# First products on rounded weights, warm-ups in two parts, and the last root on ScalarE and VectorE

### Which function is being tuned?

```python
# x: [128 graphs, 128 nodes, 256], adj: [128, 128, 128], float32
x = _layernorm(x + _L0_gnn_ref(x, adj, W0))        # the front: degree-weighted neighbours
x = _layernorm(x + _L1_gnn_ref(x, adj, nodemask, Wqk, Wv))
x = _layernorm(x + _L2_gnn_ref(x, adj, W1, b1, gamma, beta, W2, b2))
x = _layernorm(x + _L3_gnn_ref(x, adj, Wv, bv, aw, ab, Wk, bk))   # its last layernorm is the end

def _L0_gnn_ref(x, adj, W):
    deg = jnp.sum(adj, axis=-1, keepdims=True)
    agg = jnp.einsum('bij,bjf->bif', adj, x) / jnp.maximum(deg, EPS)
    return jax.nn.relu(jnp.einsum('bnf,of->bno', jnp.concatenate([x, agg], axis=2), W))

def _layernorm(x, eps=1e-05):
    m, v = jnp.mean(x, -1, keepdims=True), jnp.var(x, -1, keepdims=True)
    return (x - m) / jnp.sqrt(v + eps)
```

### What does the change do?

The first pair's products neighbors:0 and self:0 are issued in another sequence: first the eight products on rounded weights, which wait only for the rounding, then the four on the weights' remainder. keep_warm is split in two parts of two multiplications each in place of six, the second of which waits for the first split of x. Ten moves are made in the orders of the first tasks. The last root is taken by a square root on ScalarE and a reciprocal on VectorE in place of an addition and a power on GpSimd; a small square root (ready_sqrt) stands earlier in ScalarE's order. Only the parts of the orders that differ are shown.

```diff
-KEEP_WARM = (6,)
+KEEP_WARM = (2, 2)
 PE_ORDER = """
-    mixer:0@0 keep_warm:0@1 neighbors:0@1 self:0@2 aggregate:0@3 neighbors:1@4 neighbors:2@5 neighbors:3@6 aggregate:1@7 aggregate:2@0
-    self:1@1 self:2@3 self:3@2 aggregate:3@4 ...
+    mixer:0@0 keep_warm:0@1 keep_warm:1@1 neighbors:0@1 self:0@2 neighbors:1@4 aggregate:0@3 neighbors:2@5 self:1@1
+    neighbors:3@6 aggregate:1@7 aggregate:2@0 self:2@3 self:3@2 aggregate:3@4 ...
 DVE_ORDER = """
-    count_edges:0 invert_count:0 split_first_b:0 split_first_a:0 make_dn:0 split_wb:0 sum_degree:0 split_wa:0
-    invert_degree:0 split_xwb:0 count_edges:1 add_x1:0 count_edges:2 count_edges:3 count_edges:4 split_xwb:1 split_xwb:2
+    count_edges:0 invert_count:0 split_first_b:0 split_first_a:0 split_wb:0 sum_degree:0 split_wa:0 invert_degree:0
+    split_xwb:0 make_dn:0 count_edges:1 add_x1:0 count_edges:2 count_edges:3 split_xwb:1 split_xwb:2 count_edges:4
...
-    sum_last:7 make_a:7 make_b:7"""
+    sum_last:7 root_last:7 make_a:7 make_b:7"""
 ACT_ORDER = """
-    round_adjT:0 scale_inc:0 round_first_b:0 round_first_a:0 copy_mixer:0 round_mixer:0 round_wb:0 round_wa:0 round_xT:1
-    round_xwb:0 round_xT:2 round_xT:3 scale_agg:0 round_adjT:1 round_adjT:2 round_xwb:1 round_adjT:3 round_adjT:4
-    round_xwb:2 relu_x1:0 round_wv:0 scale_inc:1 ...
+    round_adjT:0 scale_inc:0 round_first_b:0 round_first_a:0 round_wb:0 round_wa:0 copy_mixer:0 round_xT:1 round_xwb:0
+    round_xT:2 round_xT:3 scale_agg:0 round_adjT:1 round_adjT:2 round_xwb:1 round_adjT:3 round_xwb:2 round_adjT:4 relu_x1:0
+    round_wv:0 round_mixer:0 scale_inc:1 ...
...
-    ... copy_one:6 round_edgesT:7 round_hop:6 copy_one:7 make_out:4
-    copy_zero:6 round_hop_a:7 round_hop_b:7 copy_zero:7 make_out:5 make_out:6"""
+    ... copy_one:6 round_edgesT:7 ready_sqrt:7 round_hop:6 copy_one:7
+    make_out:4 copy_zero:6 round_hop_a:7 round_hop_b:7 copy_zero:7 make_out:5 sqrt_last:7 make_out:6"""
 POOL_ORDER = """
-    split_adjT:0 split_mixer:0 floor_degree:0 split_xT:1 split_xT:2 mask_adj:0 split_xT:3 split_adjT:1 split_adjT:2
-    split_adjT:3 split_adjT:4 split_wv:0 mask_adj:1 floor_degree:1 floor_degree:2 split_two:0 sum_x1:0 split_xT:4 split_xT:5
+    split_adjT:0 floor_degree:0 split_xT:1 split_xT:2 mask_adj:0 split_xT:3 split_adjT:1 split_adjT:2 split_adjT:3
+    split_adjT:4 split_wv:0 split_mixer:0 mask_adj:1 floor_degree:1 floor_degree:2 split_xT:4 sum_x1:0 split_xT:5 split_xT:6
+    split_two:0 ...
...
-    ... root_out:4 lower_hop:6 lower_hop_a:7 lower_hop_b:7 root_out:5 root_out:6 root_last:7"""
+    ... root_out:4 lower_hop:6 lower_hop_a:7 lower_hop_b:7 root_out:5 root_out:6"""
...
-            def root_last(t):
-                pool.wait_ge(S["sum_last"], count("sum_last", t.pair))
-                next_step(pool.tensor_tensor(variance_eps[:, N_OUT, t.pair], moments[:, N_OUT, t.pair, :, 1], eps_col[:], ALU.add))
-                pool.tensor_tensor(rstd[:, N_OUT, t.pair], variance_eps[:, N_OUT, t.pair], minus_half[:], ALU.pow).then_inc(S["root_last"], 1)
...
             def keep_warm(t):
+                if t.pair == 1:
+                    pe.wait_ge(S["split_first_a"], count("split_first_a", 0))
                 for _ in range(KEEP_WARM[t.pair]):
...
+            def first_product(bank, t, first, rounded, split):
+                pe.wait_ge(S[rounded], count(rounded, 0))
+                for b, rest in enumerate(("split_first_a", "split_first_b")):
+                    pe.wait_ge(S[rest], count(rest, 0))
+                    for c in range(FC):
+                        for n, nodes in enumerate((xT_hi, xT_lo)):
+                            pe.matmul(halves(bank)[:, b], of(nodes, t)[:, c, b], w0_hi[:, first + c, :], start=b == 0 and c == 0 and n == 0, stop=False,
+                                      skip_group_check=True)
+                pe.wait_ge(S[split], count(split, 0))
+                for b in range(PAIR):
+                    for c in range(FC):
+                        last = pe.matmul(halves(bank)[:, b], of(xT_hi, t)[:, c, b], w0_lo[:, first + c, :], start=False, stop=c == FC - 1,
+                                         skip_group_check=True)
+                return last
...
             def neighbors(t):
                 bank = take(t, "neighbors")
...
+                if t.pair == 0:
+                    last = first_product(bank, t, FC, "round_wb", "split_wb")
...
             def self_product(t):
...
                 if t.pair == 0:
...
+                    last = first_product(bank, t, 0, "round_wa", "split_wa")
...
+            def ready_sqrt(t):
+                act.wait_ge(zeroed, 13)
+                act.activation(sqrt_ready[:], eps_col[:, 0:1], ACT.Sqrt).then_inc(S["ready_sqrt"], 1)
+
+            def sqrt_last(t):
+                act.wait_ge(S["sum_last"], count("sum_last", t.pair))
+                act.activation(deviation[:], moments[:, N_OUT, t.pair, :, 1], ACT.Sqrt, bias=eps_col[:, 0:1]).then_inc(S["sqrt_last"], 1)
...
+            def root_last(t):
+                dve.wait_ge(S["sqrt_last"], count("sqrt_last", t.pair))
+                dve.reciprocal(rstd[:, N_OUT, t.pair], deviation[:]).then_inc(S["root_last"], 1)
```

More of the change, by code:

```diff
@@ L26 @@
 PE_ORDER = """
-    mixer:0@0 keep_warm:0@1 neighbors:0@1 self:0@2 aggregate:0@3 neighbors:1@4 neighbors:2@5 neighbors:3@6 aggregate:1@7 aggregate:2@0
-    self:1@1 self:2@3 self:3@2 aggregate:3@4 mixer:1@5 mixer:2@6 mixer:3@7 neighbors:4@1 neighbors:5@0 neighbors:6@3
-    aggregate:4@5 make_g:0@6 neighbors:7@1 flip_x1:0@7 aggregate:5@0 mixer:4@3 self:4@4 self:5@2 aggregate:6@5 mixer:5@6
-    keys:0@1 flip_x1:1@7 make_scores:0@3 weigh:0@4 mixer:6@6 mixer:7@1 keys:1@3 flip_x1:2@7 self:6@4 self:7@6 weigh:1@0
@@ new lines @@
+    neighbors:3@6 aggregate:1@7 aggregate:2@0 self:2@3 self:3@2 aggregate:3@4 mixer:1@5 mixer:2@6 mixer:3@7 neighbors:4@1
+    neighbors:5@0 neighbors:6@3 aggregate:4@5 make_g:0@6 neighbors:7@1 flip_x1:0@7 aggregate:5@0 mixer:4@3 self:4@4 self:5@2
+    aggregate:6@5 mixer:5@6 keys:0@1 flip_x1:1@7 make_scores:0@3 weigh:0@4 mixer:6@6 mixer:7@1 keys:1@3 flip_x1:2@7 self:6@4
+    self:7@6 weigh:1@0 aggregate:7@2 flip_x1:3@3 keys:2@1 spread:1@5 values:0@7 keys:3@4 gather_w:1@0 weigh:2@2 flip_x1:4@5
@@ new lines @@
+    values:1@3 flip_x1:5@1 weigh:3@6 keys:4@0 make_bias:0@7 values:2@4 weigh:4@2 keys:5@5 make_mean:0@3 spread:3@1 weigh:5@0
+    values:3@7 mix:0@6 mix:1@2 spread:5@5 values:4@3 gather_w:3@0 hidden_a:0@1 hidden_b:0@6 gather_w:5@5 hidden_b:1@2
+    flip_x1:6@0 hidden_a:1@1 flip_h_b:0@4 flip_h_a:0@5 flip_x1:7@6 values:5@7 keys:6@3 keys:7@0 flip_h_b:1@1 weigh:6@2
+    flip_h_a:1@6 mix:2@7 weigh:7@3 project:0@5 hidden_b:2@4 spread:7@0 mix:3@6 hidden_a:2@7 project:1@2 gather_w:7@3
+    convolve:0@1 hidden_b:3@5 hidden_a:3@0 flip_h_b:2@6 mix:4@7 mix:5@4 flip_h_a:2@1 values:6@3 flip_h_b:3@2 values:7@0
@@ L40 @@
+    convolve:1@5 project:2@6 flip_x3:0@7 flip_h_a:3@3 hidden_a:4@4 hop_two_a:0@1 hidden_a:5@0 mix:6@5 hidden_b:4@2
+    hidden_b:5@6 flip_x3:1@7 hidden_b:6@3 flip_h_a:4@4 flip_h_b:4@0 flip_h_b:5@5 hidden_a:6@2 hop_two_a:1@6 mix:7@7
+    convolve:2@4 flip_h_a:5@0 hop_two_b:0@2 hidden_a:7@5 hop_two_b:1@3 flip_h_a:6@7 flip_h_b:6@4 hidden_b:7@0 project:3@5
     spread_scores:0@7 flip_h_b:7@4 project:4@0 flip_h_a:7@7 spread_scores:1@1 project:5@2 convolve:3@3 convolve:4@6
@@ L81 @@
     sum_one:6 sum_out:5 invert_rows:7 stats_out:5 sum_one_a:7 sum_one_b:7 moments_out:5 sum_out:6 stats_out:6 moments_out:6
-    sum_last:7 make_a:7 make_b:7"""
+    sum_last:7 root_last:7 make_a:7 make_b:7"""
 ACT_ORDER = """
-    round_adjT:0 scale_inc:0 round_first_b:0 round_first_a:0 copy_mixer:0 round_mixer:0 round_wb:0 round_wa:0 round_xT:1
-    round_xwb:0 round_xT:2 round_xT:3 scale_agg:0 round_adjT:1 round_adjT:2 round_xwb:1 round_adjT:3 round_adjT:4
-    round_xwb:2 relu_x1:0 round_wv:0 scale_inc:1 scale_inc:2 scale_inc:3 round_two:0 round_xwb:3 scale_agg:1 scale_agg:2
@@ new lines @@
+    round_xT:2 round_xT:3 scale_agg:0 round_adjT:1 round_adjT:2 round_xwb:1 round_adjT:3 round_xwb:2 round_adjT:4 relu_x1:0
+    round_wv:0 round_mixer:0 scale_inc:1 scale_inc:2 scale_inc:3 round_two:0 round_xwb:3 scale_agg:1 round_xT:4 scale_agg:2
+    round_xT:5 round_xT:6 scale_inc:4 copy_mixer:1 round_mixer:1 copy_mixer:2 round_mixer:2 round_xwb:4 round_xT:7
+    copy_mixer:3 round_xwb:5 round_mixer:3 make_x1:0 round_xwb:6 round_adjT:5 relu_x1:1 relu_x1:2 scale_agg:3 round_g:0
+    scale_agg:4 copy_x1T:0 round_xwb:7 round_adjT:6 round_x1T:0 copy_mixer:4 relu_x1:3 scale_inc:5 scale_inc:6 make_x1:1
@@ new lines @@
+    round_adjT:7 scale_inc:7 copy_mixer:5 round_w1:0 copy_keys:0 round_x1T:1 copy_x1T:1 make_x1:2 copy_mixer:6 relu_x1:4
+    scale_agg:5 copy_mixer:7 copy_keys:1 copy_x1T:2 round_x1T:2 scale_agg:6 relu_x1:5 make_x1:3 relu_x1:6 round_wk:0
+    copy_x1T:3 round_x1T:3 scale_agg:7 exp_w:1 copy_keys:2 make_x1:4 prob_w:1 relu_x1:7 copy_w:1 make_x1:5 copy_keys:3
```

(49 more changed lines are left out.)

### Where does the old version spend its time?

One profiled execution on the slowest core, in us unless ns is written; L12 is line 12 of the kernel. 1 busy time (PEld: TensorE's weight loads), 2 busy tenths in 40 slices (PEclk: granted clock), 3 DMA queues, 4 the chain that ended last, 5 costly groups with the idle time before them and its releaser, 6 DMA issues.

```text
span 207.3 us, 4820 instructions; the slowest of 8 cores (204.6 to 207.3 us)
## 1 busy us (share of the span) xinstructions
PE 196.7 (95%) x1529; PEld 190.3 (92%) x1529; DVE 158.3 (76%) x525; ACT 147.8 (71%) x325; POOL 144.3 (70%) x259
## 2 busy tenths in 40 slices
PE   8499999999999999999999999999999999999970
PEld 8499999999999988998899889999999999999960
DVE  1347457887659599996799789995688986997993
ACT  4548989999992798755973985394448896767652
POOL 5178999999999989169493940187968395475762
PEclk9969999999999999999999999999999999999995
DMA  5898997768200000000000000001000023002014
GB/s 76 260 248 254 270 213 202 198 153 257 63 25 5 0 2 3 0 0 3 2 2 3 0 0 0 5 0 30 25 0 3 0 77 105 27 26 80 0 54 152
DMA packets 10261, 14.62 MB, mean 71 GB/s; under 512 B 1398, under 2 KB 5884, under 8 KB 10236
## 3 DMA queue, kind: packets, MB, share of 16 engines
q1 hardware_dynamic: 10236, 14.31, 24.6%
HBM read 12.21 MB, written 2.10 MB: 69 GB/s over the span
## 4 chain that ended last, share of the span: by engine, by line
PE 90%; DMA 4%; DVE 3%; SPq 0%; POOLq 0%; ACT 0%; issue 0%; DVEq 0%; POOL 0%
PE bank L833 24%; PE bank L834 24%; PE bank L835 24%; DMA units_middle<-in_w 4%; PE bank L954 4%; PE bank L995 3%; PE bank L853 3%; PE bank L1014 3%; PE bank L985 2%; PE bank L1064 1%; PE bank L863 1%; DVE bank L1607 0%; PE bank L872 0%; PE bank L883 0%; DVE bank L1624 0%; DVE stats L1421 0%
## 5 line engine op out<-in xcount | busy, mean ns | idle before, releaser
L833 PE MATMUL bank<-w_hi,units_split 128*128 128x256 f32 (+1 forms) x160 | 50.9, 318 | 2.9 <-DVE w_lo L1368 2.9
L835 PE MATMUL bank<-w_hi,units_split 128*128 128x256 f32 (+1 forms) x160 | 49.4, 309 | 0.0
L834 PE MATMUL bank<-w_lo,units_split 128*128 128x256 f32 (+1 forms) x160 | 49.3, 308 | 0.0
L833 PEld LDWEIGHTS bank<-w_hi,units_split 128*128 128x128 f32 x160 | 30.8, 192 | 4.1 <-DVE w_lo L1368 3.1
L835 PEld LDWEIGHTS bank<-w_hi,units_split 128*128 128x128 f32 x160 | 30.7, 192 | 1.4
L834 PEld LDWEIGHTS bank<-w_lo,units_split 128*128 128x128 f32 x160 | 30.8, 192 | 1.0
L760 POOL TENSOR_TENSOR rstd<-variance_eps,minus_half 128x2 f32<-128x2 f32 x39 | 27.1, 694 | 3.1
L1180 ACT ACTIVATE units_middle<-units_middle,offset,rstd 128x256 f32<-128x256 f32 x48 | 26.1, 594 | 3.3 <-POOL offset L763 3.0
L1406 DVE TENSOR_TENSOR units_split<-bank,units_split 128x512 fp32r<-128x512 f32 x32 | 21.7, 684 | 6.0 <-ACT units_split L1170 5.6
L1421 DVE BATCH_NORM_STATS2 stats<-units_middle 128x6 f32<-128x256 f32 x48 | 17.4, 410 | 2.7 <-POOL units_middle L780 2.7
L833 PE MATMUL bank<-wk_hi,units_split 128*128 128x256 f32 x64 | 18.4, 288 | 0.0
(11 more groups left out here) (186 smaller groups left out, 673.4 us busy)
## 6 DMA issues: line engine op xcount, KB each, us to landing
xT_in<-in_nodes_t SPq DMA_DIRECT2D x8, 256.0 KB, 8.5
x_in<-in_nodes SPq DMA_DIRECT2D x8, 256.0 KB, 3.8
out<-y_out SPq DMA_DIRECT2D x7, 256.0 KB, 2.0
adjT_in<-in_nodes_t SPq DMA_DIRECT2D x8, 128.0 KB, 6.7
adj_in<-in_nodes_t SPq DMA_DIRECT2D x8, 128.0 KB, 8.2
masks_in<-in_nodes SPq DMA_DIRECT2D x8, 128.0 KB, 5.6
adj_c<-in_nodes_t SPq DMA_DIRECT2D x8, 128.0 KB, 2.5
units_wide<-in_w SPq DMA_DIRECT2D x2, 512.0 KB, 3.8
```

The lines of the kernel that those rows point to most:

```text
L833: pe.matmul(dst, rows[0], columns[0], start=start, stop=False)
L834: pe.matmul(dst, rows[0], columns[1], start=False, stop=False)
L835: return pe.matmul(dst, rows[1], columns[0], start=False, stop=stop)
```

### What were the times without the change?

| what | value |
|---|---|
| time, median of 3 | 209.4 us (209.03 to 226.57) |
| the profiled execution: its time, span of its slowest core | 209.06 us, 207.3 us |
| TensorE busy | 196.7 us, 95% of the span |
| VectorE, ScalarE, GpSimd busy | 158.3, 147.8, 144.3 us |
| chain that ended last, share of TensorE | 90% |
| span and granted clock of cores 0 to 3 | 204.9 (0.989), 204.6 (0.994), 204.6 (0.994), 206.2 (0.982) |
| span and granted clock of cores 4 to 7 | 206.7 (0.981), 205.8 (0.991), 207.3 (0.981), 204.8 (0.995) |
| loads and stores | 14.62 MB, most of it in the first quarter of the span |

### What was expected?

TensorE was taken to bound the kernel. From 209.4 us, 0.7 came off for the earlier start and 1.5 for the kept clock, and 0.3 was added for the end: 207.5 us, range 206.0 to 209.2.

### What happened to the run time?

Slower: a run takes 1.5% more time than it did.

The changed kernel took 211.19 us (median of 7 executions, the lowest 210.6), the one before 208.47 us beside it (median of 7). The ratio is 1.0148, with a 95% interval of 1.0115 to 1.018: the change made the kernel about 3.1 us slower. The profiled execution took 210.61 us.

The account below looks back on a forecast made before the run.

Parts of the forecast that it names:

- the premise that TensorE hardly waits behind its first products: Whole kernel: TensorE hardly waits between its first and last products, so an earlier start is carried to the end.
- The start of the first products: Front, neighbors:0: eight of twelve products need no remainder and start about 0.7 us earlier; cores that kept their clock gain at most 0.7.
- The clock: Front, 12.0 to 15.5 us: a shorter pause lets the slowest core keep its clock, regaining about 1.5 us; chance 0.6.
- The end: Last stores: the square root delays make_out:6 and the store queued ahead of the last two, losing about 0.3 us.
- The wait for the root: End, VectorE: 1.08 us waiting for GpSimd's root becomes 0.55 with square root, reciprocal and two hand-overs.
- The new table's load: ScalarE, before the root: the load falls into an idle 1.12 us and costs nothing.
- The rival: Front: four warm-ups instead of six make the clock fall sooner on more cores, some 210.5 us; no separate chance given.

### Why was the prediction wrong?

The forecast was 207.5 us, within 206.0 to 209.2; the changed kernel took 211.19. The main cause of the slowdown is the ten moves in the orders, not the new products, the warm-ups or the root. With all moves undone and the rest of the change kept, the kernel ran at 0.9993 of the time before (0.9972 to 1.0014); with them it ran at 1.0148. The step that failed is the premise that TensorE hardly waits behind its first products, so that an earlier start is carried to the end. It put the moves at nothing, and they cost 2.5 us in the cores that kept their clock.

- **The start of the first products** was said to come 0.7 us earlier, since eight of twelve wait only for the rounded weights. That held: before, the first product started 1.41 to 1.50 us after the rounding of the weights had begun, and with the moves undone 0.66 to 0.68 us after it. But the gain that reaches the end is about 0.3 us, worked out: with the moves undone the cores that kept their clock took 204.9 us against 204.8, and the new end costs nearly 0.4. Where the rest of the 0.7 went was not taken apart.

- **The clock** was said to give back 1.5 us. This step failed by its base. In the profiled execution of before three of eight cores fell to the 1.2 GHz level near 11 us, and I took it for the usual case; the 209.4 us was a median of three executions, one of them of 226.57. Over the executions taken beside the experiments 16 of 312 cores of that kernel were fallen ones (the clock low for a stretch, the mean granted clock under 0.9865), and its medians were 208.47 us beside the changed kernel, 207.94 and 207.48 beside the experiments, so there was little to give back. With the moves undone, and four warm-ups in place of six, 1 of 104 cores fell in two runs, and none in the profiled executions. The Trainium skill, in "TensorE: Matmul & The Clock Gate", Part 1, gives 1.2 GHz for the cold state and 2.4 GHz for the warm one; the windows agree, the fallen stretch stands at 0.50 of full speed with 18 products in 3.4 us.

- **The moves** were not costed at all: this is the step whose lack decided the outcome. From 11 to 50 us GpSimd works nearly without a gap (0.2 to 1.2 us of waits in all on the cores before that kept their clock), and TensorE's products there need the remainders that it makes. In the changed order GpSimd takes split_xT:4, the remainder of the fifth pair's x, ahead of split_two:0 and sum_x1:0, two steps whose inputs are there. ScalarE rounds that x only at 22.2 us (22.17 on core 1 before, 22.21 on core 0 after), so GpSimd stood idle for 1.45 us. Putting these two steps back ahead, and nothing else, brought the ratio from 1.0148 to 1.0038 and the cores that kept their clock from 207.4 to 205.9 us.

- **The order on TensorE** was also passed over. neighbors:1, the second pair's product, now stands ahead of aggregate:0. On core 3 it asks for that pair's remainder at 10.9 us, when GpSimd hands it over at 11.7, so TensorE waits 0.9 us. ScalarE, which needs aggregate:0, stands idle for 1.71 us, and the rounding of adjT:1, the second pair's adjacency, behind it reaches GpSimd 0.6 us late. With aggregate:0 ahead again the cores that kept their clock took 206.4 in place of 207.4 us; with both orders put right, 205.3.

- **How the delay became a fall of the clock.** On core 3 GpSimd is late with what ScalarE needs to normalize x1, and ScalarE waits 0.36 us for it at 39.9 to 40.2. Behind that, in ScalarE's order, comes the copy of the first pair's keys (43.45 to 44.02), and weigh:0, the first pair's attention scores on TensorE, waits for that copy, 0.65 us at 43.5 to 44.1. With this wait there, 29 of 48 cores were at the lower mean clock, and in the profiled execution three cores fell right behind it, at 44.2 to 44.5 us, for 3.4 us each, which is 1.4 us of the span (208.8 against 207.4). As one of eight is enough to set the time, the slowest core always was a fallen one. With the two steps on GpSimd put back the wait was gone, and 1 of 72 cores fell. Where aggregate:0 alone was put back, the wait stayed and 19 of 32 fell, in the profiled execution six of eight and all behind it: the time did not move (1.0145), though the cores that kept their clock gained 1.0 us. No run took away the wait at weigh:0 alone: one of 0.3 us at 32 us came and went with it.

- **The end** was said to lose 0.3 us, although the root comes 0.5 us sooner, because the square root stands ahead of make_out:6, the normalizing of the seventh pair, and the store behind that ahead of the last two. That was right: from the start of the last product to the end of the span the cores took 7.07 us before and 7.44 after, mean of eight. The wait for the root fell from 1.08 to 0.57 us, forecast 0.55. The new table's load was said to fit into 1.12 us in which ScalarE is idle. It took 1.28 us, so the next rounding came 0.3 us later behind the one ahead of it than before (1.84 against 1.54 us), but TensorE did not wait there.

- **The rival** I had named, a clock that falls because there are fewer warm-ups, gave a time near the measured one (210.5 us) for a reason that did not hold: with four warm-ups and the moves undone the clock fell no more often than before, and with the moves the falls that a trace shows came at 43.4 to 45.2 us, behind a wait that the moves made.

The sum, in cores that kept the clock: 204.8 before, about -0.3 for the new front, +0.4 for the end, +2.1 for the two orders, +0.4 for the other moves, 207.4 after. The fall at 44 us brings the slowest core to 208.8. The +0.4 is what is left over, and the moves were never run with the old products and six warm-ups, so that they would cost the same there is not shown. With the moves undone the kernel took 207.53 us, the figure of the forecast, but from 207.48 before: that they agree is luck, as a base 1.9 us too high and the 1.5 us taken off it nearly cancel.

### What carries over to other kernels?

An order of tasks is a schedule for an engine that may have no slack: before a task is moved up, see when its input is there, and what had been filling the engine until then. Here two steps moved from ahead of a third to behind it left an engine with no slack idle for 1.45 us, though TensorE looked like the only limit in the averages. And a profiled execution in which three cores of eight show a rare fall of the clock is not a base for a gain; compare the cores that are free of it, and count how often it comes.

### What did the runs show of the hardware?

- In the changed kernel a wait of 0.63 to 0.65 us of TensorE at 43.3 to 44.4 us, behind a stretch in which it was busy, was followed by 3.4 us at the 1.2 GHz level on three of eight cores and not on the others, in the same execution. A wait of 1.7 us at 10.5 to 12.3 us, together with one of 0.68 at 25.3 to 26.0 us, passed with no fall on core 0 of the kernel with the two steps on GpSimd put back. How long a single wait is does not tell whether the clock falls.
- ScalarE's change of table took 1.28 us: on core 3 the load began at 194.12, right behind the rounding before it, and the square root started at 195.41, right behind the load. The Trainium skill, in "ScalarE: Activation LUTs", section "What ACT_TABLE_LOAD costs", gives 1283 ns for the load, which the trace matches, and about 1380 ns of drain with it, which this trace does not show. No second load followed, though copies and normalizings came after.

```profile
194.12 1.28 ACT L1231 ACT_TABLE_LOAD   x1
195.41 0.20 ACT L1231 ACTIVATE sqrt_ready<-eps_col 128x1 f32<-128x1 f32 x1
195.52 0.62 ACT L1217 ACTIVATE units_split<-units_middle 128x512 fp32r<-128x512 f32 x1
```
